# 321 products of the identity with itself at 72 places of the tensor engine's program, in the first three turns of a software-pipelined kernel

## The chip, the cores and the metric

The kernel runs on one core of one Trainium2 chip. The metric is the time of one execution on the device in microseconds (us). Five engines run programs of their own and wait for each other at semaphores: PE (the tensor engine, whose weight loads are shown apart as PEld), DVE (vector), ACT (scalar), POOL (GpSimd) and SP, which issues DMAs.

## The reference

32 sequences of 750 steps with 32 features are cut into 92 patches each, and each patch becomes a vector of 128. Two layers follow, each an attention part and a feed-forward part around residual sums:

```
h = tok(x, W, b)                       # 32 x 92 x 128
h = h + attn0(layernorm(h), ...)       # 2 gated layers, softmax(relu(...)) @ x, two sigmoid gates
h = h + ffn0(layernorm(h), ...)        # product keys: 8 heads, top 16 of 64 + 64 keys, gelu experts
h = h + attn1(layernorm(h), ...)       # with positions, softmax(q k) @ v
h = h + ffn1(layernorm(h), ...)        # 2 shared experts, top 4 of 16 routed experts, gelu
```

All weights and results are float32.

## The kernel before

The 32 sequences are 8 groups of four, 368 tokens each (`G = 8`, `N = 368`), and most steps work on a whole group as 128 partitions by 368 columns, or on its three sub-tiles of 128, 128 and 112 tokens. The order of the work is written out by hand: each step of a group has a due time in **ticks** in one of four tables, `PE_AT`, `ACT_AT`, `DVE_AT` and `POOL_AT`, and group g does it at tick `entry + 496 * g` (`S = 496`, function `due`). Each engine's program is a loop over the ticks that emits what is due, in the fixed order of the `if`s in the loop. Ticks are no time: they only set each engine's order, and the semaphores do the rest. I call 496 ticks a **turn**. A group needs some 1120 ticks, so in the first turn (ticks up to about 520) only group 0 is at work, and with it almost one serial chain; in the second and third turns two groups are, and from the fourth on three, together with the tiles of the routed experts. In the profiled execution the turns begin, at the first transpose of a group's patches, at 14.7, 125.0, 252.1 and 382.2 us.

Names that come up below. On PE, in a group's order: `patch_pieces` (transposes of `xin`), `patch_product` (four products with `wtokT`), `ln_in` and `ln_back` (transposes into and out of a layer norm, whose middle is on DVE, POOL and ACT), `gated` (products with `tw` and `cw`), `score_row`, `first_values`, `first_scores`, `turn_probs`, `probs_times_values`, `gate` (`ffw`, `frw`), `queries` (`wqcT`, `bqc`), `turn_queries` (transposes of `qc`), `half_squares` (`halfones`), `key_scores` (`keysBD`), `expert_input` (`dnT`), `turn_cells`, `slots` (`wcell`, `ecell`), `sums` (one-hot matrices in `hot16`, float16), `experts_up` (`upR`), and from there the second layer. On DVE the search of the best keys and pairs (`MAX8`, `FIND_INDEX8`, `MATCH_REPLACE8`), the one-hot matrices (`hot`), the statistics of the layer norms (`token_stats`, tile `bn`) and the sums of the gated layers.

PE's results lie in eight banks, `bank0` to `bank7`. `DN[1]` is `bank7`: it takes half of the transposed experts once in the setup (tick 261, read by ACT before PE passes `expert_input` of tick 354), and later the transposed tiles of the routed experts (`turn_x`), of which the first is due at tick 1677. The helper `mm` at line 575 issues every plain product, `tr` at line 579 every transpose; in the trace a float32 product is two MATMUL records and a transpose one.

Of the kernel before, what the change touches and what calls it, by code (L numbers as in the profile page):

```python
# [60 lines left out]
for _name, _n in ROWS:  # L61
# [26 lines left out]
FETCH_LAG = 100  # L88
FETCH_PACE = 9
ADD_LAG = 12  # L90
PE_AT = dict(
    patch0=27, patch1=29, product=33, ln_in_a0=41, ln_back_a0=80, gated00=114, gated01=115, gated10=121,
    gated11=130, score_row=154, values_a=165, scores_a=174, turn_probs_a=211, att_a=214, gate0=227, gate1=230,
# [34 lines left out]
def due(at, tick):  # L128
    g, r = divmod(tick - at, S)
    return g if r == 0 and 0 <= g < G else None  # L130
# [65 lines left out]
for _bl in range(NBLK):  # L196
    _t = S * (BLOCKS[_bl][-1] + 2) + SCATTER_START
    for _g in BLOCKS[_bl]:
        for _i in range(XDMAS):
            SCATTER_AT[_t] = (_bl, _g, _i)  # L200
            _t += SCATTER_PACE
    _t = EVAC[RB[RB_BASE[_bl + 1] - 1]] + FETCH_LAG
    for _g in BLOCKS[_bl]:
        for _i in range(XDMAS):
            FETCH_AT[_t] = (_g, _i)
            _t += FETCH_PACE
        _t += ADD_LAG
        ADD_AT[_t] = _g
        _t += ADD_LAG
SETUP_PE_AT, SETUP_ACT_AT, SETUP_DVE_AT, HALVE_AT = {SETUP_PE: 0}, {SETUP_ACT: 0}, {SETUP_DVE: 0}, {HALVE: 0}  # L210
FIRST = min(min(t.values()) for t in (PE_AT, ACT_AT, DVE_AT, POOL_AT))
assert len(SCATTER_AT) == len(FETCH_AT) == G * XDMAS and len(ADD_AT) == G
# [5 lines left out]
def build(nc, a, out):  # L218
    ctx = ExitStack()
    with ctx:  # L220
        def sb(name, shape, dt=F32):
            return ctx.enter_context(nc.sbuf_tensor(name, shape, dt))
# [6 lines left out]
        UP, DN = bank[4:6], bank[6:8]  # L229
# [4 lines left out]
        ident = sb("ident", [128, 128])  # L234
# [226 lines left out]
        def _(sp):  # L461
# [76 lines left out]
            def load_tiles(x):  # L538

                _, bl, _, n = BATCHES[RB[x]]  # L540
                t = XB * (x - RB_BASE[bl])
                after(sp, xt_t, x - 1)
                if t == 0:
                    sp.wait_ge(xs_out, 16 * XDMAS * (BLOCKS[bl][-1] + 1))
                sp.dma_start(xbuf[:, x % 2, 0:n, :],
                             xs_dram[bl % 2][TS * t:TS * (t + n), :].rearrange("(t p) d -> p t d", p=TS)
                             ).then_inc(x_ld[x % 2], 16)

            def keep_tiles(x):

                b = RB[x]
                _, bl, _, n = BATCHES[b]
                t = XB * (x - RB_BASE[bl])
                if t == 0 and bl >= 2:
                    sp.wait_ge(g_in, 16 * XDMAS * (BLOCKS[bl - 2][-1] + 1))
                sp.wait_ge(dn_out, b + 1)
                sp.dma_start(ys_dram[bl % 2][TS * t:TS * (t + n), :].rearrange("(t p) d -> p t d", p=TS),
                             ybuf[:, x % 2, 0:n, :]).then_inc(ys_out[x % 2], 16)
# [14 lines left out]
        def _(pe):  # L573
            def mm(o, lhsT, rhs, start=True, stop=True):
                return pe.matmul(o, lhsT, rhs, start=start, stop=stop)  # L575

            def tr(o, src):
                n = src.shape[0]
                return pe.transpose(o, src, ident[0:n, 0:n])  # L579
# [283 lines left out]
            def turn_comb(g):  # L863
                pe.wait_ge(comb_ready, g + 1)
                if g in LAST:
                    pe.wait_ge(rt_rows, LAST[g] + 1)
                else:
                    pe.wait_ge(ks_out, 9 * min(g + 2, G))
                for s, (o, n) in enumerate(SUBS):
                    ins = tr(B0[0:NE, o:o + n], comb[0:n, g % 2, s, :])  # L870
                ins.then_inc(comb_t, 1)


            def turn_x(x):

                n = BATCHES[RB[x]][3]
                pe.wait_ge(x_ld[x % 2], 16 * (x // 2 + 1))
                after(pe, xt_c, x)
                for i in range(n):
                    ins = tr(DN[1][:, 128 * i:128 * i + 128], xbuf[:, x % 2, i, :])  # L880
                ins.then_inc(xt_t, 1)
# [50 lines left out]
            for tick in range(FIRST, TICKS):  # L932
                def at(name):
                    return due(PE_AT[name], tick)

                def block_at(name):
                    return LAST.get(due(PE_AT[name], tick))

# [77 lines left out]
                    pick(bl)  # L1016
                if (g := at("turn_comb")) is not None:
                    turn_comb(g)
                if (x := TURN_AT.get(tick)) is not None:
                    turn_x(x)  # L1020
                if (k := UP_AT.get(tick)) is not None:
# [180 lines left out]
        def _(ae):  # L1202
# [188 lines left out]
            def gelu(k):  # L1391
                kind, _, t = ITEMS[k][:3]
                ae.wait_ge(ff_up, k + 1)
                after(ae, ff_dn, k - 2)
                if kind == "S":
                    ae.activation(hid[:, k % 3, :, :].rearrange("p f n -> p (f n)")[:, 0:N], UP[k % 2][:, 0:N], ACT.Gelu,
                                  bias=col("b1", FC * t + ITEMS[k][3])).then_inc(ff_gelu, 1)
                    return
                for f in range(FC):
                    bias = wbuf[:, R_OF[k] % RING, 2 * F + f:2 * F + f + 1]  # L1400
                    ins = ae.activation(hid[:, k % 3, f, :], UP[k % 2][:, 128 * f:128 * f + 128], ACT.Gelu, bias=bias)  # L1401
                ins.then_inc(ff_gelu, 1)
# [557 lines left out]
```

## Time and profile before

| | us |
|---|---|
| median of 3 runs | 1353.42 |
| lowest and highest | 1350.69, 1354.23 |
| the profiled execution | 1348.17 |
| its span, first to last instruction | 1346.3 |
| PE busy | 1101.7 (82%) |
| DVE busy | 924.7 (69%) |
| POOL busy | 737.2 (55%) |
| ACT busy | 657.1 (49%) |
| chain that ended last: DVE, PE, POOL | 35%, 29%, 19% |

The shares are means over stages that differ much: PE is busy three to seven tenths in the first tenth of the span and nine tenths later. The row of the granted clock (PEclk) tells how much of its full speed PE had in each fortieth of the span.

### The profile page before, as it was taken

The page shows a single profiled execution, that of the slowest core. Times are in us where ns is not written, and L with a number is a line of the kernel's source. Part 1 is how long each engine was busy: PE and PEld are TensorE (multiplying, and loading weights), DVE is VectorE, ACT ScalarE, POOL GpSimd, SP SyncE. Part 2 cuts the span into 40 slices and gives each one's busy share as a digit, 9 for nine tenths or more (in the row PEclk, how much of TensorE's full clock was granted, in tenths as well). Part 3 has the DMA queues.
Part 4 walks back from the last instruction along what each step waited for, and adds up shares of the span by engine and source line. Part 5 has one row for each costly group of instructions (what it writes and reads, how often), then busy time and mean ns, then how long its engine had stood idle before and what let it go on. Part 6 is the DMA issues. An engine that isn't in the chain of part 4 may idle for free.

```text
span 1346.3 us, 24865 instructions
## 1 busy us (share of the span) xinstructions
PE 1101.7 (82%) x7523; PEld 864.1 (64%) x7523; DVE 924.7 (69%) x5871; ACT 657.1 (49%) x1656; POOL 737.2 (55%) x927
## 2 busy tenths in 40 slices
PE   3567678787788898899887988898978998997992
PEld 2334454565456777677666766777766787986882
DVE  1139986997798778977898599858993699613011
ACT  1233214442534467456644466656544674674561
POOL 1026134511567367146778773347787887666753
PEclk8566559685968898989898989998988999997996
DMA  4600000000002334143314543144146564765792
GB/s 104 184 0 10 3 1 1 12 1 1 1 11 83 110 105 137 41 126 109 92 58 120 152 126 96 57 138 114 57 133 186 162 192 154 239 207 152 246 301 75
DMA packets 96654, 137.91 MB, mean 102 GB/s; under 512 B 9285, under 2 KB 71176, under 8 KB 96520
## 3 DMA queue, kind: packets, MB, share of 16 engines
q0 software_dynamic: 30336, 100.85, 24.3%
q1 hardware_dynamic: 66184, 35.47, 9.4%
q8 instruction: 60, 0.98, 0.3%
q14 instruction: 74, 0.61, 0.2%
HBM read 112.76 MB, written 23.53 MB: 101 GB/s over the span
## 4 chain that ended last, share of the span: by engine, by line
DVE 35%; PE 29%; POOL 19%; issue 7%; ACT 6%; DMA 3%; SPq 0%; POOLq 0%; DVEq 0%; ACTq 0%
PE bank L575 26%; POOL gbuf L1140 5%; DVE idx L1625 4%; POOL wbuf L1164 3%; PE bank L579 3%; POOL xs_dram L1154 3%; DVE idx L1607 3%; DVE sc L1613 3%; DVE hot L1675 3%; DVE cand L1637 2%; DVE top L1619 2%; DVE hot L1682 1%; DMA wbuf<-in_c_experts_dram,wrow 1%; DVE best L1634 1%; DVE cand L1646 1%
## 5 line engine op out<-in xcount | busy, mean ns | idle before, releaser
L1401 ACT ACTIVATE hid<-bank,wbuf 128x128 f32<-128x128 f32 x672 | 192.8, 380 | 73.2 <-PE bank L575 72.8
L575 PE MATMUL bank<-xTs,wbuf 128*128 128x128 f32 x1344 | 197.3, 294 | 8.6 <-DMA wbuf<-in_c_experts_dram,wrow 8.0
L1164 POOL DMA_INDIRECT wbuf<-in_c_experts_dram,wrow x168 | 170.8, 1017 | 59.8 <-issue 33.8
L575 PE MATMUL bank<-wbuf,hid 128*128 128x128 f32 x1344 | 188.6, 286 | 6.7 <-ACT ybuf L1413 5.1
L575 PEld LDWEIGHTS bank<-xTs,wbuf 128*128 128x128 f32 x1344 | 179.0, 206 | 23.0 <-issue 13.9
L575 PEld LDWEIGHTS bank<-wbuf,hid 128*128 128x128 f32 x1344 | 173.0, 201 | 12.9 <-ACT hid L1401 6.3
L1154 POOL DMA_INDIRECT xs_dram<-xtok,slot x96 | 101.7, 1059 | 35.6 <-issue 27.1
L1140 POOL DMA_INDIRECT gbuf<-ys_dram,slot x96 | 94.1, 980 | 46.7 <-issue 39.2
L1804 DVE SCALAR_TENSOR_TENSOR otile<-gbuf,wk,otile 128x128 f32<-128x128 f32 (+1 forms) x96 | 33.2, 400 | 102.6 <-DMA gbuf<-ys_dram,slot 101.8
L1547 DVE BATCH_NORM_STATS2 bn<-bank 128x6 f32<-128x128 f32 (+1 forms) x96 | 22.2, 286 | 103.7 <-PE bank L579 103.3
L1129 POOL TENSOR_TENSOR cw_<-cw_,zr 128x432 f32<-128x432 f32 (+1 forms) x24 | 24.8, 1034 | 97.9 <-DVE zr L1657 97.7
L1625 DVE FIND_INDEX8 idx<-top,sc 128x8 uint16<-128x64 f32 (+1 forms) x384 | 75.1, 217 | 0.0
L1607 DVE FIND_INDEX8 idx<-top,sc 128x8 uint16<-128x64 f32 (+1 forms) x384 | 75.1, 217 | 0.0
L1613 DVE MATCH_REPLACE8 sc<-top,sc 128x64 f32<-128x64 f32 (+1 forms) x384 | 74.9, 209 | 0.0
L575 PEld LDWEIGHTS bank<-hot 96*128 96x128 f16 x1472 | 57.3, 110 | 23.5 <-DVE hot L1682 22.3
L1102 POOL TENSOR_TENSOR inv<-inv,nhalf 128x16 f32<-128x16 f32 (+1 forms) x24 | 70.4, 2934 | 2.0
L575 PE MATMUL bank<-hot 96*128 96x64 f16 x1472 | 59.2, 210 | 13.3 <-DVE hot L1682 13.1
L575 PE MATMUL bank<-keysBD,qnT 128*128 128x256 f32 (+1 forms) x192 | 64.1, 465 | 4.1 <-ACT nrm L1321 2.7
L1675 DVE TENSOR_SCALAR hot<-pi 96x256 f16<-96x256 int16 (+1 forms) x384 | 66.1, 252 | 0.0
L575 PE MATMUL bank<-hnT,dnT 128*128 128x368 f32 x128 | 58.7, 544 | 4.4 <-ACT act L1300 4.4
L1078 POOL TENSOR_TENSOR early<-early,arec 92x368 f32<-92x368 f32 x8 | 6.4, 797 | 101.3 <-DVE arec L1577 101.2
L1085 POOL TENSOR_TENSOR act<-act,blockmask 128x1472 f32<-128x1472 f32 x16 | 52.7, 3296 | 16.5 <-ACT act L1300 16.5
(266 smaller groups left out, 2679.0 us busy)
## 6 DMA issues: line engine op xcount, KB each, us to landing
xbuf<-xs_dram SPq DMA_DIRECT2D x39, 256.0 KB, 4.6
ys_dram<-ybuf SPq DMA_DIRECT2D x39, 256.0 KB, 2.8
xs_dram<-gbuf SPq DMA_DIRECT2D x2, 2432.0 KB, 16.2
xin<-in_x_dram SPq DMA_DIRECT2D x8, 372.0 KB
wbuf<-in_c_experts_dram,wrow POOLq DMA_INDIRECT x168, 5.1
xs_dram<-xtok,slot POOLq DMA_INDIRECT x96
gbuf<-ys_dram,slot POOLq DMA_INDIRECT x96
w<-in_L_ffn_se_w_dram SPq DMA_DIRECT2D x2, 512.0 KB
```

The source lines that it names most:

```text
L575: return pe.matmul(o, lhsT, rhs, start=start, stop=stop)
L579: return pe.transpose(o, src, ident[0:n, 0:n])
L1085: pool.tensor_tensor(v, v, blockmask[:, :].unsqueeze(1).broadcast_to([128, (q1 - q0) * N // 8, 8]), ALU.mult).then_inc(act_masked, 1)
L1102: pool.tensor_tensor(inv[0:n, k % 2, :], inv[0:n, k % 2, :], nhalf[0:n, :], ALU.pow).then_inc(n_inv, 1)
L1140: pool.indirect_dma_start(gbuf[0:n, s, k, :], None, ys_dram[bl % 2], bass.IndirectOffsetOnAxis(slot[0:n, bl % 2, u, k:k + 1], 0)).then_inc ...
L1154: pool.indirect_dma_start(xs_dram[bl % 2], bass.IndirectOffsetOnAxis(slot[0:n, bl % 2, u, k:k + 1], 0), xtok[0:n, g % 2, s, :], None).then ...
L1164: pool.indirect_dma_start(wbuf[:, r % RING, :], None, a["c_experts"], bass.IndirectOffsetOnAxis(wrow[:, bl % 2, t:t + 1], 0)).then_inc(w_i ...
L1401: ins = ae.activation(hid[:, k % 3, f, :], UP[k % 2][:, 128 * f:128 * f + 128], ACT.Gelu, bias=bias)
L1607: ins = dve.max_index(idx[0:n, r, c, 0:8], top[0:n, r, c, 0:8], sc[0:n, r, c, :])
L1613: ins = dve.match_replace(sc[0:n, r, c, :], top[0:n, r, c, 0:8], sc[0:n, r, c, :], TAKEN)
L1625: ins = dve.max_index(idx[0:n, r, c, 8:16], top[0:n, r, c, 8:16], sc[0:n, r, c, :])
L1675: dve.tensor_scalar(ph[:, 0:n // 4, p, :], pi[:, 0:w].rearrange("p (g t) -> p g t", t=8), float(p), None, ALU.is_equal)
```

## The change

A table `FILL` of pairs (tick, n) is added, 72 pairs with 321 products in all, at ticks 28 to 1602. At such a tick PE's loop emits n plain products of the float32 identity `ident` (128 by 128) with itself into the first 128 columns of `bank7`, behind whatever else is due at that tick before `turn_x`. They wait for nothing, signal nothing, and nobody reads what they write. No other engine's program changes.

```
+FILL = [(28, 2), (32, 2), (40, 2), (79, 15), (113, 2), (114, 2), (120, 8), (129, 2), (153, 8), (164, 2), (173, 3),
...
+FILL_AT = {t: i for i, (t, n) in enumerate(FILL)}
...
                 if (g := at("turn_comb")) is not None:
                     turn_comb(g)
+                if (i := FILL_AT.get(tick)) is not None:
+                    for _ in range(FILL[i][1]):
+                        mm(DN[1][:, 0:128], ident[:, :], ident[:, :])
                 if (x := TURN_AT.get(tick)) is not None:
                     turn_x(x)
```

Three places of PE's program. In the rows the tile that is written stands left of the arrow, what is read right of it, then the shape and, in brackets, the semaphores waited for; `bank7<-ident` are the added products. The line numbers of the changed kernel are four higher.

PE in the first turn, the two gated layers of group 0. Before:

```order
L575 MATMUL bank1<-early,tw 128x368 [waits ln_out_A,wts_in]
L575 MATMUL bank1<-early,cw 128x368 [waits hw_act]
L575 MATMUL bank1<-early,tw 128x368 [waits hw_x]
L575 MATMUL bank1<-early,cw 128x368 [waits hw_act]
L575 MATMUL bank1<-early,cols 1x368 [waits hw_x]
```

and with the change:

```order
L579 MATMUL bank7<-ident 128x128 x15
L583 MATMUL bank1<-ident,early 128x128 [waits ln_xn_A]
L583 MATMUL bank1<-ident,early 128x128
L583 MATMUL bank1<-ident,early 128x112
L579 MATMUL bank7<-ident 128x128 x2
L579 MATMUL bank1<-early,tw 128x368 [waits ln_out_A,wts_in]
L579 MATMUL bank7<-ident 128x128 x2
L579 MATMUL bank1<-early,cw 128x368 [waits hw_act]
L579 MATMUL bank7<-ident 128x128 x8
L579 MATMUL bank1<-early,tw 128x368 [waits hw_x]
```

Between any two steps of group 0 that wait, some of the new products stand now, two where the next step waits for ACT alone, 8 to 15 where it waits for several steps on other engines.

PE in the second turn, the sums of group 0's first sub-tile (`hot16`) between the gated layers of group 1. Before:

```order
L575 MATMUL bank1<-early,tw 128x368 [waits ln_out_A]
L575 MATMUL bank1<-early,cw 128x368 [waits hw_act]
L575 MATMUL bank2<-hot16 128x64 [waits q_hot]
L575 MATMUL bank2<-hot16 128x64 x31
L575 MATMUL bank3<-hot16 128x64 x32
```

and with the change:

```order
L579 MATMUL bank1<-early,tw 128x368 [waits ln_out_A]
L579 MATMUL bank7<-ident 128x128 x2
L579 MATMUL bank1<-early,cw 128x368 [waits hw_act]
L579 MATMUL bank7<-ident 128x128 x14
L579 MATMUL bank2<-hot16 128x64 [waits q_hot]
L579 MATMUL bank2<-hot16 128x64 x31
L579 MATMUL bank3<-hot16 128x64 x32
```

Fourteen products stand ahead of the wait for DVE's one-hot matrices.

PE late in the second turn, around the third queries of group 1 (`qc`) and the transposes of group 0's last layer norm (`xtok`), with the change (before, the same rows stand there without the two of `bank7`):

```order
L579 MATMUL bank7<-ident 128x128 x4
L583 MATMUL bank0<-ident,qc 128x112 [waits q_z]
L583 MATMUL bank0<-ident,qc 128x112 x3
L579 MATMUL bank7<-ident 128x128 x13
L579 MATMUL bank1<-hnT,dnT 128x368 [waits in_act,ln_out_A]
L579 MATMUL bank0<-halfones,sqT 112x4 [waits q_out]
L579 MATMUL bank0<-halfones,sqT 112x4 x3
L583 MATMUL bank2<-ident,xtok 128x128 [waits ln_xn_B]
```

The thirteen products are not next to the step that waits for the layer norm: an expert's input product and the half squares, due at the same tick as that step, come between.

## Rows read from the trace of the kernel before

**Rows 1.** The page's slices, each a fortieth of the span, in tenths.

```profile
DVE  1139986997798778977898599858993699613011
...
PEclk8566559685968898989898989998988999997996
```

**Rows 2.** Windows: length; busy us and (instructions) by engine; granted PEclk; DMA share, GB/s.

```profile
24.50:89.30 64.80, 38.24 (x96) 20.75 (x97) 9.46 (x25) 15.40 (x37) 8.81 (x13) 0.50 0.38 106
89.30:137.10 47.80, 33.46 (x104) 18.81 (x103) 42.75 (x361) 17.33 (x32) 26.86 (x36) 0.71 0.03 9
137.10:205.40 68.30, 48.50 (x296) 32.19 (x297) 57.70 (x308) 15.89 (x37) 13.08 (x22) 0.55 0.00 1
205.40:236.10 30.70, 24.55 (x103) 14.36 (x102) 21.60 (x175) 15.86 (x35) 14.60 (x14) 1.00 0.00 1
236.10:301.00 64.90, 51.27 (x290) 37.97 (x290) 60.28 (x418) 28.00 (x61) 22.96 (x41) 0.79 0.02 7
437.70:1346.30 908.60, 786.83 (x6007) 658.51 (x6006) 612.94 (x3834) 509.05 (x1337) 574.32 (x681) 0.93 0.45 137
```

**Rows 3.** The chain of waits, 24.4 to 78.2 us, summed by engine and line.

```profile
by line: PE bank L575 44.6%; PE bank L579 8.6%; issue 4.4%; ACT early L1240 4.3%; ACT early L1222 4.3%; POOL rstd L1071 3.2%; ACT early L1272 2.2%; ACT early L1255 2.1%; DVE early L1558 2.1%; DVE early L1559 2.1%; DVE early L1560 2.1%; POOL
```

**Rows 4.** Timeline of PE: start, us, what, count, [idle before, releaser]; three steps twice.

```profile
17.62 4.43 PE L575 MATMUL bank<-early,wtokT 128*128 128x368 f32 x8 [0.56 <-ACT early L1227]
27.38 0.88 PE L579 MATMUL bank<-ident,early 128*128 128x128 f32 x3 [4.12 <-ACT early L1240]
35.11 1.59 PE L575 MATMUL bank<-early,tw 128*128 128x368 f32 x2 [2.38 <-DVE early L1560]
...
128.63 2.74 PE L575 MATMUL bank<-early,wtokT 128*128 128x368 f32 x8 [0.56 <-ACT early L1227]
...
266.06 0.54 PE L579 MATMUL bank<-ident,early 128*128 128x128 f32 x3 [0.82 <-ACT early L1240]
...
267.68 0.78 PE L575 MATMUL bank<-early,tw 128*128 128x368 f32 x2
```

**Rows 5.** Timeline of PE: 128-column products back to back, at either clock.

```profile
714.45 1.98 PE L575 MATMUL bank<-xTs,wbuf 128*128 128x128 f32 x8
716.22 1.98 PE L575 MATMUL bank<-early,ffw 128*128 128x368 f32 x4
...
1163.43 1.06 PE L575 MATMUL bank<-xTs,wbuf 128*128 128x128 f32 x8
1164.32 1.06 PE L575 MATMUL bank<-wbuf,hid 128*128 128x128 f32 x8
```

**Rows 6.** Timeline of PE at two of the places shown above.

```profile
144.99 3.60 PE L575 MATMUL bank<-hot 96*128 96x64 f16 x64 [1.18 <-DVE hot L1682]
...
243.28 0.80 PE L575 MATMUL bank<-hnT,dnT 128*128 128x368 f32 x2
...
248.60 0.87 PE L579 MATMUL bank<-ident,xtok 128*128 128x128 f32 x3 [2.78 <-ACT xtok L1240]
```

**Rows 7.** Timeline of DVE: four of its waits.

```profile
108.82 2.12 DVE L1601 MAX8 top<-sc 128x8 f32<-128x64 f32 x16 [1.81 <-ACT sc L1329]
...
198.03 0.69 DVE L1589 TENSOR_REDUCE qv<-sq 128x8 f32<-128x512 f32 x1 [1.60 <-ACT sq L1306]
...
214.12 0.69 DVE L1547 BATCH_NORM_STATS2 bn<-bank 128x6 f32<-128x128 f32 x3 [11.62 <-PE bank L579]
...
283.88 0.54 DVE L1558 TENSOR_TENSOR early<-early 128x368 f32<-128x368 f32 x1 [1.81 <-ACT early L1222]
```

**Rows 8.** Windows as in rows 2, around two runs of the one-hot products.

```profile
277.10:280.50 3.40, 3.40 (x66) 3.40 (x64) 2.85 (x19) 0.00 (x0) 1.16 (x1) 0.50 0.00 0
280.50:283.90 3.40, 3.40 (x20) 2.45 (x18) 1.31 (x3) 2.05 (x5) 0.00 (x0) 1.00 0.03 7
...
307.80:311.20 3.40, 3.40 (x61) 3.40 (x59) 3.30 (x32) 0.00 (x0) 0.00 (x0) 0.50 0.03 5
311.20:314.60 3.40, 2.41 (x4) 0.76 (x3) 3.30 (x20) 0.57 (x1) 0.47 (x1) 0.50 0.00 0
```

More of the change, by code:

```diff
@@ L90 @@
 ADD_LAG = 12
+FILL = [(28, 2), (32, 2), (40, 2), (79, 15), (113, 2), (114, 2), (120, 8), (129, 2), (153, 8), (164, 2), (173, 3), (210, 12), (213, 2), (226, 2), (229, 2), (259, 9), (362, 3), (378, 2), (384, 8), (400, 2), (424, 3), (483, 5), (486, 2), (487, 9), (504, 2), (522, 1), (524, 2), (528, 2), (536, 2), (558, 4), (609, 2), (610, 2), (613, 14), (625, 2), (639, 3), (660, 2), (669, 3), (706, 17), (709, 2), (722, 2), (724, 1), (751, 10), (755, 1), (776, 9), (828, 6), (880, 3), (968, 5), (979, 2), (983, 4), (1000, 13), (1024, 2), (1032, 2), (1054, 4), (1071, 3), (1106, 2), (1107, 2), (1202, 8), (1205, 2), (1218, 2), (1220, 5), (1247, 10), (1272, 9), (1324, 6), (1376, 3), (1464, 6), (1475, 2), (1479, 4), (1496, 13), (1520, 2), (1540, 5), (1546, 2), (1602, 2)]
 PE_AT = dict(
@@ L209 @@
         _t += ADD_LAG
+FILL_AT = {t: i for i, (t, n) in enumerate(FILL)}
 SETUP_PE_AT, SETUP_ACT_AT, SETUP_DVE_AT, HALVE_AT = {SETUP_PE: 0}, {SETUP_ACT: 0}, {SETUP_DVE: 0}, {HALVE: 0}
@@ L1018, in _ @@
                     turn_comb(g)
+                if (i := FILL_AT.get(tick)) is not None:
+                    for _ in range(FILL[i][1]):
+                        mm(DN[1][:, 0:128], ident[:, :], ident[:, :])
                 if (x := TURN_AT.get(tick)) is not None:
```

## The prediction, written before the changed kernel ran

> **What bounds the kernel now.** I read four views, in this order. First the page's slices [rows 1]: PE's granted clock is at five to six tenths in many of the first twelve slices and at eight to ten tenths later, and DVE, nearly idle in the first three slices, is at eight or nine tenths in most of those that follow. So the first turns are the ones in which PE runs slowly, and the question is where that is paid for. Windows cut where the clock steps [rows 2] put numbers on it. From 24.5 to 89.3 us it stands at 0.50, the lower of its two levels (1.2 against 2.4 GHz), for all 64.8 us, and PE is busy 38.24 of them, DVE 9.46: one group's serial chain. From 89.3 to 137.1 (0.71) and from 137.1 to 205.4 (0.55) DVE is busy 42.75 of 47.8 and 57.70 of 68.3 us; from 236.1 to 301 (0.79) it is busy 60.28 of 64.9. There DVE sets the pace, and a faster PE can give back only what DVE waits. Behind 437.7 us the clock is at 0.93, and nothing is added there.
>
> Next the chain of waits for 24.4 to 78.2 us [rows 3]: 44.6 + 8.6 = 53.2% of 53.8 us, 28.6 us, is PE itself, all at the low clock. The rest is fixed work on ACT, DVE and POOL between PE's steps. Last, PE's own timeline [rows 4]: each of PE's steps in the first turn follows an idle stretch, 0.56 us behind one ACT step, 2.38 behind three DVE steps, 4.12 behind a layer norm.
>
> **What is added, and its price.** Four products of the same shape (8 records) take 1164.32 - 1163.43 = 0.89 us at the full clock, 0.22 each, and 716.22 - 714.45 = 1.77 at the half clock, 0.44 each [rows 5]. The 321 new ones are therefore 71 us of PE at the full clock, 142 at the half. They cost nothing where PE would have waited anyway. Fifteen stand ahead of the wait of 4.12 us: 3.3 us at the full clock fit, 6.6 at the half don't. Eight stand ahead of one of 2.38: 1.8 fit, 3.5 don't. Two ahead of each 0.56: 0.44 fit, 0.88 don't [rows 4, 5]. So the cover for nearly every place holds if the clock is high, and the counts look too big by half if it is low. But then PE has no idle time left at all, and that is the state in which the clock rose before: in the window before 280.5 us PE was busy 3.40 of 3.40 us, and it stood at 1.00 in the next [rows 8]. A low clock should thus correct itself within a few microseconds, at the price of one overrun of 1 to 3 us.
>
> Three kinds of place don't fit by the rows. Fourteen products (3.1 us) stand ahead of the sums at 144.99, where PE waits only 1.18 us [rows 6]. But the two gated products before it run at the half clock there, 1.59 us each; at the full clock they are 0.78 [rows 4], and with the transposes and slots ahead of them PE comes to this wait some 2 us earlier. The wait is then about 3 us, and the fourteen just fill it; the signal is DVE's and does not move. Thirteen (2.9 us) stand ahead of the product at 243.28, which waits for nothing, while the wait they would fill, 2.78 us, comes two steps later at 248.60 [rows 6]. That product and the half squares are late by 2.9 us, but end before 248.60 all the same, at the full clock, and what needs them on PE comes behind the layer norm's transposes: hidden, and late by about 2 us if the clock is low. The third turn has the same place. Six places with one to five products stand where there is hardly any wait now; together I take 1 us of delay on the path for them.
>
> **What the clock gives back.** The same steps at both clocks [rows 4]: the gated product 1.59 and 0.78 us (0.49), three transposes 0.88 and 0.54 (0.61), the patch product 4.43 and 2.74 (0.62; its first part is before the clock is recorded, and by its length at the half clock). I take 0.56, between them. Part by part:
> - 24.4 to 78.2 us: 28.6 us of PE on the chain times 0.44 is **12.6 us**. Nothing else is late next here: the chain is serial, every other piece is fixed work behind a PE step. Behind it the queries have no fill and PE idles about 4 us for DVE and POOL, so I expect the clock to fall there and take nothing for 78 to 89.
> - 14 to 24.5 us: the patch product would be 1.7 us shorter if the two short waits ahead of it, filled, raise the clock before it. Four new products at the half clock cost some tenths. Half of it: **0.8 us**.
> - Behind 89.3 us I count only what DVE waits for PE [rows 7]. At 108.82 it waits 1.81 us for key scores whose four PE steps ran at the half clock and would be over 3 us shorter: the whole 1.8. Ahead of 198.03 it waits 1.60, and on that path PE's transposes (0.88 us against 0.54 [rows 4]) and its queries, four records with 512 columns, run at the half clock and give over 2 us; both paths into that step get shorter, and I take 2.6, the wait and 1.0 of another just before it. The wait of 11.62 ahead of 214.12 is PE's: transposes of the queries and the experts' sum, at the half clock until 205.4 [rows 2], give 2.0. At 283.88 it waits 1.81, and 0.8 just before, for a long run of PE, in which the one-hot products of 277.1 to 280.5 and what leads up to them stand at 0.50 [rows 8]; at the full clock it would be over 3 us shorter, so both waits go: 2.6. In the third turn the waits of 198.03 and 214.12 come again 130 us later, for 4.5 together. Four short ones (152.9, 261.9, 414 and 417 us) add 3.0. The sum is 16.5. The clock won't be high throughout, since stretches without fill remain, and the fills on no wait cost the 1 us: I take three quarters, **12.3 us**.
>
> Sum: 12.6 + 0.8 + 12.3 = 25.7 us. The profiled execution took 1348.2 us, so it would be 1322.5. It lay 5.2 us below the median of its kernel's runs, so I put the median of the changed kernel at 1353.4 - 25.7 = 1327.7, and predict **1327**. I see nothing in the rest of the program that would take it back. From the fourth turn on all engines work by the same order, only earlier; DMA is all but idle between 89 and 301 us, with shares of 0.00 to 0.03 [rows 2], so no load is waited for that could now be late.
>
> **The rivals.**
> *A, the products don't move the clock and cost their time: slower.* The place is the first turn, 24.5 to 89.3 us, and it decides if the clock stays at 0.50 there. Then 13 places with 69 products take 69 x 0.44 = 30.5 us, against 64.8 - 38.24 = 26.6 us of idle time [rows 2], of which some 7 are at steps without fill: 11 us late on a serial chain. In the later turns the other 246 take 109 us against 54 of idle time in the windows to 301 us and about half as much behind them; DVE hides most, and a third of the excess, some 10 to 17 us, comes through. That is 1353 + 11 + 14 = 1378. For it speaks that all of these products are the identity on itself, nearly all zeros, and that two runs of one-hot products, also nearly all zeros, filled their windows alike with PE busy 3.40 of 3.40, yet the clock rose after one (280.5 to 283.9 at 1.00) and not after the other (311.2 to 314.6 at 0.50) [rows 8]. Against it: the one did rise, and the new ones are full-height, full-width float32 products like those that run at 1.00 later. Chance 0.07.
> *B, only the first turn gains.* DVE's waits are short, several of them together with another wait that lies close behind, and the fills that don't fit eat the rest: 13.4 us and nothing else, 1340. The 85 to 94% that DVE is busy in those windows [rows 2] speak for it, the two waits of 11 us against it. Chance 0.13.
> *C, no change.* The clock rises late and falls at each layer norm, and gain and overruns cancel: 1353. Chance 0.04.
> *D, all slow work is paid back.* If PE's order, not DVE, held the later turns back, each busy microsecond at the half clock would return 0.44: 38.2, and of the next windows 0.58 x 33.5, 0.9 x 48.5 and 0.42 x 51.3 at that clock, 123 us in all to 301 us, times 0.44 is 54 [rows 2]; that gives 1299. DVE's busy time is against it. Chance 0.05. Beside it stands a rule of the Trainium skill ("TensorE: Matmul & The Clock Gate", section "Terms"): the penalty of the throttle is the throttled time times the part of the clock that is lacking. By it the same windows, 181 us at half clock, would return 91 us, 1262. The trace does not agree for the first of them, where 64.8 us at 0.50 hold only 28.6 + a few us of PE on the chain [rows 2, 3].
>
> **How the numbers follow.** The forecast's own case, a gain of 15 to 38 us, has 0.71: 38 is the first turn's 13.4 with the whole 16.5 and 8 more from 78 to 89 us and from the fourth turn; 15 is the first turn at 10 and the rest at a third. The range has to leave out no more than 0.2: it takes in the forecast's case and most of B, 1312 to 1344, and leaves out A, C and D (0.16). Faster by over 0.3% (4 us, about what a measurement of this kernel can tell from no change) are the forecast, B and D: 0.89. Within it 0.04, slower 0.07.
>
> **What would show it.** In the profile after, the windows of the first turn should stand at 0.8 to 1.0 up to the queries, the gated products at 0.8 us, and the wait ahead of the transposes behind the first layer norm should be under 1 us with the new products in it. The second turn should begin near 111 us instead of 125, the fourth near 357 instead of 382, and the distance from there to the end should be as before. It is wrong if the clock stays at 0.50 under the new products, if steps behind a fill start later than their releaser allows, or if DVE's waits are gone and the turns still have their old length.

## The result, and the profile after

The changed kernel took 1327.84 us, the median of 4 runs (1327.05, 1327.75, 1327.92 and 1338.5), against 1352.06 for the kernel before (4 runs, 1346.17 to 1354.23). The medians differ by 24.2 us. The ratio is 0.984, with a 95% interval from 0.980 to 0.988; it takes in the run of 1338.5 and says 1.6%, some 21.5 us. The profiled execution after took 1327.05 us with a span of 1325.2, against 1348.2 and 1346.3 before; within this pair of profiles the gain is 21.1 us, and that is what the traces below have to add up to.

The page after, the same slices as in [rows 1], the chain's sum by engine (before: DVE 35%, PE 29%, POOL 19%) and the group of the new products (two records each):

```profile
DVE  1259959995999499949996799868983799413011
...
PEclk9978989888987999999889989998988999997996
...
DVE 42%; PE 22%; POOL 19%; issue 8%; ACT 4%; DMA 4%; SPq 1%; POOLq 0%; DVEq 0%; ACTq 0%
...
L579 PE MATMUL bank<-ident 128*128 128x128 f32 x642 | 93.3, 295 | 0.0
```

The fives and sixes of the clock in the first twelve slices are gone. PE has left part of the chain to DVE. The new products were busy 93.3 us, and the idle time just before them is 0.0: they wait for no engine.

The windows after, cut at the long steps of its clock (the means of 0.96 and 0.91 hold short low stretches), with the columns of [rows 2]:

```profile
18.70:25.50 6.80, 6.32 (x44) 5.22 (x42) 5.30 (x17) 0.57 (x1) 2.12 (x6) 1.00 0.37 96
25.50:28.90 3.40, 1.22 (x8) 1.06 (x9) 0.00 (x0) 1.62 (x4) 0.67 (x2) 1.00 0.31 96
28.90:32.30 3.40, 3.40 (x10) 2.22 (x10) 0.00 (x0) 0.57 (x1) 0.00 (x0) 0.50 0.14 23
32.30:63.10 30.80, 24.94 (x165) 19.58 (x164) 7.30 (x19) 8.91 (x23) 2.32 (x5) 1.00 0.72 208
63.10:80.10 17.00, 10.85 (x24) 6.27 (x25) 2.17 (x6) 4.30 (x10) 5.02 (x4) 0.50 0.00 0
80.10:125.00 44.90, 36.37 (x198) 26.66 (x197) 41.67 (x351) 17.33 (x32) 26.02 (x36) 0.96 0.03 10
125.00:182.50 57.50, 44.49 (x371) 35.96 (x371) 55.89 (x313) 13.87 (x35) 12.14 (x21) 0.91 0.00 1
182.50:189.30 6.80, 6.59 (x73) 6.59 (x74) 2.60 (x5) 0.57 (x1) 1.83 (x2) 0.50 0.01 2
...
437.70:1325.20 887.50, 767.02 (x5845) 640.42 (x5843) 594.32 (x3739) 499.37 (x1312) 571.51 (x671) 0.93 0.45 138
```

Where [rows 2] had 64.8 us at 0.50 in one piece, two pieces are left: 3.4 us from 28.9, and 17 us from 63.1, the queries, which have no fill (so not every wait of group 0's steps was given products). Behind 437.7 the clock is the 0.93 of before.

The timeline of PE after, with the columns of [rows 4]:

```profile
17.37 3.30 PE L579 MATMUL bank<-early,wtokT 128*128 128x368 f32 x8
...
21.72 3.51 PE L579 MATMUL bank<-ident 128*128 128x128 f32 x30
27.50 0.54 PE L583 MATMUL bank<-ident,early 128*128 128x128 f32 x3 [2.27 <-ACT early L1247]
...
28.68 1.34 PE L579 MATMUL bank<-early,tw 128*128 128x368 f32 x2 [0.19 <-ACT early L1257]
...
30.68 1.60 PE L579 MATMUL bank<-early,cw 128*128 128x368 f32 x2
...
34.66 0.89 PE L579 MATMUL bank<-early,tw 128*128 128x368 f32 x2 [0.51 <-DVE early L1567]
...
62.13 0.54 PE L583 MATMUL bank<-ident,early 128*128 128x128 f32 x3 [2.38 <-ACT early L1247]
63.22 2.07 PE L579 MATMUL bank<-wqcT,hnT 128*128 128x512 f32 x2 [0.56 <-ACT hnT L1257]
65.22 2.07 PE L579 MATMUL bank<-bqc,ones 1*128 1x512 f32 x2
...
113.01 0.49 PE L583 MATMUL bank<-ident,xin 93*128 93x93 f32 x4
...
131.71 3.29 PE L579 MATMUL bank<-ident 128*128 128x128 f32 x28
134.84 2.03 PE L579 MATMUL bank<-hot 96*128 96x64 f16 x64
...
182.71 3.17 PE L579 MATMUL bank<-hot 96*128 96x64 f16 x56 [0.28 <-DVE hot L1689]
185.69 2.91 PE L579 MATMUL bank<-ident 128*128 128x128 f32 x12
188.40 1.06 PE L583 MATMUL bank<-ident,qc 128*128 128x128 f32 x4
...
361.57 0.86 PE L583 MATMUL bank<-ident,xin 93*128 93x93 f32 x4
```

Four things stand here. The patch product is 3.30 us where it was 4.43, and yet the transposes behind the first layer norm start at 27.50, not earlier than the 27.38 of before. The wait ahead of them is still 2.27 us, since the 15 new products ended some 2.3 us ahead of it, and the next two gated products are slow (1.34 and 1.60); the one after them is 0.89. The queries at 63.22 and 65.22 take 2.07 us each, as before. The second turn begins with the transposes of `xin` at 113.01, the fourth at 361.57; before they were at 124.99 and 382.18. And at 185.69 six of the new products take 2.91 us at the half clock ahead of the transposes of `qc`. Before, PE waited 1.03 us at this place:

```profile
201.50 1.12 PE L579 MATMUL bank<-ident,qc 128*128 128x128 f32 x4 [1.03 <-DVE qc L1594]
```

DVE after, the steps that [rows 7] show (the first two rows: why the statistics were no earlier; that of 185.83: what the transposes of `qc` had to wait for):

```profile
23.25 0.26 DVE L1533 TENSOR_SCALAR merge<-merge 108x192 f16<-108x192 f32 x1
23.42 0.69 DVE L1554 BATCH_NORM_STATS2 bn<-bank 128x6 f32<-128x128 f32 x3
...
97.72 2.11 DVE L1608 MAX8 top<-sc 128x8 f32<-128x64 f32 x16
...
185.83 0.69 DVE L1601 TENSOR_TENSOR qc<-bank,qr 128x512 f32<-128x512 f32 x1 [2.04 <-POOL qr L1100]
...
199.38 0.69 DVE L1554 BATCH_NORM_STATS2 bn<-bank 128x6 f32<-128x128 f32 x3 [11.80 <-PE bank L583]
...
266.13 0.53 DVE L1565 TENSOR_TENSOR early<-early 128x368 f32<-128x368 f32 x1
```

The waits of 1.81 us at 108.82 and 283.88 are gone. That of 11.62 at 214.12 is there still, with 11.80: DVE had done `qc` at 186.52 (185.83 + 0.69), but PE came to its transposes at 188.40, 1.9 us late behind its own six products.

The same instruction of DVE in both traces tells how far ahead the changed kernel is at each place:

| instruction, us before | after minus before, us | of it since the row above |
|---|---|---|
| 33.36, first gate of group 0 | -0.45 | |
| 49.65 | -4.66 | 4.2 |
| 64.25 | -8.51 | 3.9 |
| 77.16, `qc` | -9.20 | 0.7 |
| 108.82, wait 1.81 gone | -11.09 | 1.9 |
| 152.87, wait 1.11 gone | -12.37 | 1.3 |
| 198.03, wait 1.60 now 0.45 | -14.93 | 2.6 |
| 214.12, wait 11.62 now 11.80 | -14.7 | -0.2 |
| 283.88, wait 1.81 gone | -17.74 | 3.0 |
| 328.55 | -18.72 | 1.0 |
| 344.24 | -19.70 | 1.0 |
| 417.44, waits before it gone | -22.91 | 3.2 |
| last instruction | -21.1 | -1.8 |

9.2 us come from the first turn and some 12 from behind it.

### The profile page after: what moved, and what is told of

Same layout as the page of the kernel before. It is cut to its first block, busy times and chain, and to the rows that moved or that the text cites. A ratio compares the mean times of both kernels' runs of the same rounds, so it can differ in the third digit from the quotient of the medians.

```text
span 1325.2 us, 26149 instructions
## 1 busy us (share of the span) xinstructions
PE 1117.3 (84%) x8165; PEld 909.0 (69%) x8165; DVE 925.5 (70%) x5871; ACT 657.9 (50%) x1656; POOL 743.3 (56%) x927
## 4 chain that ended last, share of the span: by engine, by line
DVE 42%; PE 22%; POOL 19%; issue 8%; ACT 4%; DMA 4%; SPq 1%; POOLq 0%; DVEq 0%; ACTq 0%
PE bank L579 20%; POOL gbuf L1147 5%; POOL xs_dram L1161 4%; POOL wbuf L1171 4%; DVE idx L1632 4%; DVE sc L1620 3%; DVE idx L1614 3%; DVE hot L1682 3%; DVE cand L1644 2%; DVE top L1626 2%; DMA wbuf<-in_c_experts_dram,wrow 2%; PE bank L583 2%; DVE hot L1689 2%; DVE cand L1653 2%; DVE best L1641 2%
## 5 line engine op out<-in xcount | busy, mean ns | idle before, releaser
L1171 POOL DMA_INDIRECT wbuf<-in_c_experts_dram,wrow x168 | 175.6, 1045 | 59.7 <-issue 34.9
L579 PEld LDWEIGHTS bank<-xTs,wbuf 128*128 128x128 f32 x1344 | 176.7, 204 | 23.4 <-issue 16.5
L1161 POOL DMA_INDIRECT xs_dram<-xtok,slot x96 | 104.6, 1090 | 35.5 <-issue 27.2
L579 PEld LDWEIGHTS bank<-ident 128*128 128x128 f32 x642 | 88.7, 210 | 10.2 <-issue 4.9
L579 PE MATMUL bank<-ident 128*128 128x128 f32 x642 | 93.3, 295 | 0.0
L579 PE MATMUL bank<-keysBD,qnT 128*128 128x256 f32 (+1 forms) x192 | 60.8, 446 | 4.0 <-ACT nrm L1328 2.4
L579 PEld LDWEIGHTS bank<-hot 96*128 96x128 f16 x1472 | 50.3, 103 | 20.0 <-DVE hot L1689 17.6
L579 PE MATMUL bank<-hot 96*128 96x64 f16 x1472 | 51.8, 200 | 13.3 <-DVE hot L1689 13.2
```

Source lines behind the costliest of these rows:

```text
L1161: pool.indirect_dma_start(xs_dram[bl % 2], bass.IndirectOffsetOnAxis(slot[0:n, bl % 2, u, k:k + 1], 0), xtok[0:n, g % 2, s, :], None).then ...
L1171: pool.indirect_dma_start(wbuf[:, r % RING, :], None, a["c_experts"], bass.IndirectOffsetOnAxis(wrow[:, bl % 2, t:t + 1], 0)).then_inc(w_i ...
```

## The experiments

The kernels differ from the changed one by the lines shown. The gain of each is told by its ratio to the kernel before, run on the same chip. Turn lengths go from the `xin` transposes of one turn to those of the next, in the profiled execution of each:

| | first turn | second | third | sum |
|---|---|---|---|---|
| before | 110.31 | 127.07 | 130.12 | 367.50 |
| changed | 98.76 | 124.31 | 124.25 | 347.32 |
| `e1_first_turn` | 100.12 | 127.61 | 133.06 | 360.79 |
| `e5_later_turns` | 108.75 | 122.32 | 128.61 | 359.68 |
| `e7_queries` | 91.54 | 124.33 | 124.27 | 340.14 |
| `e8_double` | 103.57 | 125.13 | 124.67 | 353.37 |
| `e11_both` | 91.81 | 124.31 | 124.17 | 340.29 |

**One part alone: the first turn.**

```
+FILL = [(t, n) for t, n in FILL if t < 300]
```

> Only the products due before tick 300 stand (16 places, 75 products). Theory: the gain is the shorter real work of PE at the full clock, part by part, and what the first turn wins up to its queries stays until the end. In the changed kernel DVE was 9.2 us early at 77 us against 21 at the end, so this kernel is 8 to 11 us below the kernel before, 1341 to 1344, with the clock of 80 to 300 us as in the kernel before (about 0.7) and the second turn beginning near 116 us. Rival B (only the first turn gains): as fast as with all 321, 1328. Rival: early gains are lost again in the later turns, since DVE sets their pace: under 4 us, 1348 or more.

1341.25 us, the median of 8 runs, against 1350.38: ratio 0.993 (0.991 to 0.995), a gain of 9.1 us. Its first turn is 10.2 us shorter than before, its second 0.5 and its third 2.9 longer. Beside the trace of before DVE is 9.0 us ahead at its step of 77.16, 2.9 at that of 417.44 and 7.2 at the end. So the expectation that the early gain simply stays was right for the total and not on the way there; no run shows why it sank and came back.

**The other part alone: behind the first turn.**

```
+FILL = [(t, n) for t, n in FILL if t > 300]
```

> Only the products due behind tick 300 stand (56 places, 246 products). Theory: the parts add up, since each stretch pays for itself: the first turn's products alone gave 9 us, all of them 21.5, so these give 10 to 14 us, 1336 to 1341, with 0.50 in 24.5 to 77 us and about 0.9 behind it. Rival B (behind the first turn DVE hides whatever PE gains): within 4 us of the kernel before, 1347 or more.

1335.44 us against 1350.23: ratio 0.989 (0.986 to 0.992), 14.8 us. Up to the queries the first turn is as slow as before, with the clock at 0.55 in the window from 24.5 to 77 us, which reads here

```profile
24.50:77.00 52.50, 30.23 (x78) 15.05 (x76) 8.30 (x25) 11.62 (x29) 3.86 (x9) 0.55 0.46 132
```

The two parts, 9.1 and 14.8 us, add up to 23.9, beside the 24.2 of both together. In the traces they don't add up on the way: by the table of turns the parts save 6.7 and 7.8 us by the fourth turn, both together 20.2. That the totals match is thus not shown to come from the same stretches. But rival B, that the first turn alone gains, falls: this run gains without the first turn, and by their ratios the changed kernel is some 12 us below `e1_first_turn`.

In this run the clock was at the full level where the changed kernel had it at 0.50, around the six products ahead of the transposes of `qc`:

```profile
195.68 1.58 PE L580 MATMUL bank<-ident 128*128 128x128 f32 x12
198.24 0.66 PE L584 MATMUL bank<-ident,qc 128*128 128x128 f32 x4 [0.97 <-DVE qc L1602]
...
209.48 0.69 DVE L1555 BATCH_NORM_STATS2 bn<-bank 128x6 f32<-128x128 f32 x3 [10.24 <-PE bank L584]
```

There they took 1.58 us and held nothing up, and DVE's long wait was 10.24 us instead of 11.62.

**The same instructions, less of the array.** Each product writes 4 columns instead of 128.

```
-                        mm(DN[1][:, 0:128], ident[:, :], ident[:, :])
+                        mm(DN[1][:, 0:4], ident[:, :], ident[:, 0:4])
```

> The same 321 products at the same places, with 4 columns instead of 128: same instructions and weight loads, almost no columns streamed. Theory: what counts is the work in the array, so the clock stays at 0.50 in 24.5 to 89 us and the time is that of the kernel before, within 4 us, 1348 to 1356. Rival (weight loads, or instructions as such, keep the clock up or the queue filled): near the changed kernel, 1326 to 1332.

1373.02 us against 1350.38: ratio 1.018 (1.014 to 1.022), 22.6 us slower. The window and one of the fills ahead of a gated product:

```profile
24.50:77.00 52.50, 50.15 (x206) 41.63 (x206) 7.88 (x24) 11.17 (x28) 3.86 (x9) 0.54 0.46 131
```

```profile
33.30 3.41 PE L579 MATMUL bank<-ident 128*128 128x4 f32 x16
36.57 1.57 PE L579 MATMUL bank<-early,tw 128*128 128x368 f32 x2
```

PE is busy 50.15 of 52.5 us and the clock is at 0.54: being busy is not what raised it. Eight of these products take 3.27 us from the first to the next step, 0.41 each, hardly less than the 0.44 of a full one at that clock [rows 5], though they write a thirty-second of it: PE's weight loads are busy 41.63 us of the window. That part I had missed, and with it the time, 1373 instead of 1348 to 1356. The change's cost without its gain is rival A as it would have been, and A's price (25 us) was near it.

**The full width, one row.** The identity's first row alone with itself.

```
+                        mm(DN[1][:, 0:128], ident[0:1, :], ident[0:1, :])
```

> The same 321 products over one row (partition) of the identity instead of 128: all 128 columns streamed, as long as before, 1 of the 128 rows of the array used. In the changed kernel the clock fell after two stretches in which PE was busy 94% and 79% and most of it was products with one row (ones). Theory: such products count little for the clock; it stays low and the fills cost their time, as with 4 columns, 1365 to 1380. Rival: only the streamed columns count, as the changed kernel, 1326 to 1332.

1391.85 us against 1350.23: ratio 1.032 (1.029 to 1.035), 41.6 us slower, and 12 us more than I expected at most.

```profile
24.50:77.00 52.50, 52.50 (x189) 38.95 (x187) 7.30 (x19) 9.54 (x24) 2.34 (x5) 0.52 0.45 131
```

PE is busy for the whole window, 52.50 of 52.50 us, on products of full width, and the clock stays at 0.52. Neither columns without rows nor, in the run before, rows without columns raised it. (My reason for the run was read wrongly: in the two stretches named above, of which one is 179.1 to 182.5 us, one-row products are under half of PE's busy time, there 1.12 of 2.71 us.)

**Other data: zeros.** Both operands are an array of zeros.

```
+        zeros = sb("zeros", [128, 128])
...
+            pool.memset(zeros[:, :], 0.0)
...
+                        mm(DN[1][:, 0:128], zeros[:, :], zeros[:, :])
```

> The same products with a tile of zeros in place of the identity on both sides; PE waits once, ahead of the first, for the memset. Theory: the clock follows how long the array is busy, not the data: as the changed kernel, 1326 to 1332, clock 0.83 or more in 24.5 to 77 us. Rival (what A was about: products of zeros don't count as work): the clock stays at 0.50 in the first turn and the products cost their time, 1360 to 1385.

1328.47 us against 1350.38: ratio 0.984 (0.980 to 0.988), the changed kernel's own, at the same mean clock over the span, 0.919, and the same 0.83 from 24.5 to 77 us. What the numbers are makes no difference that can be measured.

**Another operation: transposes.** Two transposes of the identity in place of each product.

```
+                        for half in range(2):
+                            tr(DN[1][:, 0:128], ident[:, :])
```

> Each new product becomes two transposes of the identity, one record each, of the same length together. Theory: as the changed kernel, 1326 to 1332. Rival, by the Trainium skill (TensorE: Matmul & The Clock Gate, section Part 4: PE-mode transpose), where transposes don't count as busy for the clock: it stays at 0.50 through the first turn and the fills overrun, 1360 to 1385.

1324.73 us against 1350.38: ratio 0.982 (0.979 to 0.986). The mean clock over the span is 0.921 and that of the window

```profile
24.50:77.00 52.50, 37.71 (x205) 26.11 (x204) 9.47 (x25) 14.82 (x36) 6.39 (x13) 0.83 0.46 132
```

0.83, as in the changed kernel. Transposes raise the clock as products do. The Trainium skill ("TensorE: Matmul & The Clock Gate", section "Part 4: PE-mode transpose") says that transposes don't count as activity of the engine for its clock; by it this kernel would have been slower than before. The run says otherwise, and the measurement decides.

**Fill for what was left: the queries.** 36 more products at five places of the first turn, around the queries and behind them (below tick 400 all fills write another bank, `UP[1]`, whose columns nobody needs there).

```
+FILL = sorted(FILL + [(280, 10), (288, 2), (332, 17), (339, 6), (350, 1)])
...
+                        mm((UP[1] if tick < 400 else DN[1])[:, 0:128], ident[:, :], ident[:, :])
```

> The changed kernel with 36 more products at five places of the first turn around the first queries (ticks 280, 288, 332, 339, 350), where it has none and its clock fell at 63 us and rose at 80. Those due before tick 400 write to bank5 instead, as bank7 holds the setup's transposes there. Theory: the clock stays up through the queries, their transposes, half squares and key scores, which were 9.5 us of PE at the half clock: 3 to 5 us less than the changed kernel, 1323 to 1325, and the second turn begins at 108 to 110 us. Rival: the wait ahead of the query transposes is DVE's and POOL's, and what PE gains before it is waited for again: under 1 us.

1318.40 us against 1350.23: ratio 0.976 (0.973 to 0.980), 31.8 us. The window and the queries:

```profile
24.50:77.00 52.50, 47.09 (x304) 36.95 (x304) 10.90 (x38) 17.41 (x40) 8.88 (x13) 1.00 0.46 132
```

```profile
62.10 1.13 PE L580 MATMUL bank<-wqcT,hnT 128*128 128x512 f32 x2
63.16 1.12 PE L580 MATMUL bank<-bqc,ones 1*128 1x512 f32 x2
64.21 4.06 PE L580 MATMUL bank<-ident 128*128 128x128 f32 x34
68.42 0.66 PE L584 MATMUL bank<-ident,qc 128*128 128x128 f32 x4
```

The clock is at 1.00 all through. The queries take 2.25 us instead of 4.14, and the transposes of `qc` start at 68.42 instead of 71.43. DVE is 5.85 us ahead of the changed kernel at its step of 81 us; 1.1 of it was there at 32.9 us, where in this run the clock did not fall at 28.9. The first turn is 7.2 us shorter, and the second and third as long as in the changed kernel, so the gain is kept whole. It is more than the 3 to 5 us expected. Between the two profiles 9.3 us went (spans 1315.9 and 1325.2): 5.9 of them are there from 81 us on, and most of the rest comes behind 1080 us, where both programs are the same, and isn't shown to be the 36 products' work.

**The centring off the way.** As `e7_queries`, and DVE's setup of the query weights (`wqcT`, `bqc`, `merge16`) stands behind the first layer norm's statistics instead of ahead of them.

```
+            def centre():
+                dve.wait_ge(setup_pe, 3)
+                set_link(dve.tensor_copy(wqcT[:, :], B2[:, :]))
...
+                dve.sem_inc(setup_v, 1)
+                dve.tensor_scalar(merge16[:, :, :], merge[:, :, :], 1.0 / WSCALE, None, ALU.mult)
...
+                if tick == 100:
+                    centre()
```

> The kernel with products around the first queries, and DVE's setup (the centring of the query weights and biases, 4 us) moved behind the statistics of the first layer norm. Theory: in the changed kernel the patch product was 1.1 us shorter, but the layer norm behind it did not start earlier, because DVE was still at this setup; that is what was late next. With it moved DVE's statistics start at 22 instead of 23.4 us and the whole is 1 to 2 us faster. Rival (the layer norm's middle waits for POOL or a DMA too): statistics no earlier, same time.

1319.15 us against 1352.35: ratio 0.975 (0.972 to 0.978). DVE's timeline:

```profile
22.09 0.69 DVE L1556 BATCH_NORM_STATS2 bn<-bank 128x6 f32<-128x128 f32 x3 [3.24 <-PE bank L584]
```

The statistics start at 22.09, 1.33 us before those of the changed kernel, and now wait for PE: the setup was what came last there. DVE's first gated sum starts at 30.87 instead of 31.78 in `e7_queries`. In the total this 0.9 us can't be told from nothing, so the 1 to 2 us expected were not seen.

**All fills doubled.** 642 products.

```
+FILL = [(t, 2 * n) for t, n in FILL]
```

> Each count doubled, 642 products. Theory: the counts of the changed kernel fill most of each wait, so another 321 find little room: at 0.22 us each they take 72 us, of which the first turn pays some 10 and the later ones a third of 55: 1350 to 1365, with the clock at 0.95 or more. Rival (waits much longer than the fills): under 5 us more than the changed kernel.

1333.68 us against 1350.23: ratio 0.989 (0.986 to 0.992). That is still a gain of 16.6 us, some 6 less than with 321. I had far too much here. Beside the changed kernel DVE is 1.7 us late at its first statistics and 8.8 at its step of 58 us, so 7.1 us came between, as expected for a serial chain. The rest is hardly the products' doing: in this execution the first `xin` transposes, ahead of which no product stands, are 3.4 us late already. By the table, which counts from them, the first turn is 4.8 us longer, the second 0.8 and the third 0.4; these 6.0 are what the medians differ by, 5.8. Twice the products hold the clock in the same window at 0.94, and between 240 and 437 us at 0.96 against 0.89. The other 246 extra products, 54 us at the full clock, lie behind DVE's work or are paid for by the higher clock; the two were not told apart.

**Fills in turns four to ten.** As `e7_queries`, with 218 more products at 20 places where PE waits behind tick 1676.

```
+FILL = FILL + [(1676, 30), (1743, 4), (1992, 11), (2101, 10), (2212, 8), (2488, 11), (2597, 4), (2668, 22),
...
```

> The kernel with products around the first queries, and another 218 at 20 places of the fourth to the tenth turn where PE waited 0.7 to 7.9 us in its profile, while bank7 is free. Theory: the same mechanism at a smaller stake, since the clock is at 0.93 there already and DVE and POOL hold much of the chain: 2 to 8 us less than without them, 1311 to 1317. Rival: the waits of these turns move from run to run, and the fills collide with the routed experts' products: 3 or more us slower.

1316.15 us against 1352.35: ratio 0.973 (0.970 to 0.977), beside the 0.976 of `e7_queries` no difference that can be told. The mean clock goes from 0.933 to 0.950. DVE is 2.5 to 4.7 us earlier between 1080 and 1260 us, but the ends are alike (spans 1315.8 and 1315.9). Their pages show where it went; the group of the output's sums, `e7_queries` and then `e9_all_turns`:

```profile
L1812 DVE SCALAR_TENSOR_TENSOR otile<-gbuf,wk,otile 128x128 f32<-128x128 f32 (+1 forms) x96 | 33.2, 400 | 101.3 <-DMA gbuf<-ys_dram,slot 100.4
```

```profile
L1813 DVE SCALAR_TENSOR_TENSOR otile<-gbuf,wk,otile 128x128 f32<-128x128 f32 (+1 forms) x96 | 33.2, 401 | 106.4 <-DMA gbuf<-ys_dram,slot 105.5
```

DVE waits 5 us longer for the gathers of the results: the lead of up to 4.7 us (at 1100 us) went into waits for DMA at the end.

**All three together:** the fills of `e9_all_turns` and the setup of `e10_centre`.

> Both of the former together. Theory: the gains add up, 3 to 10 us less than with the products around the first queries alone, 1309 to 1316. Rival: as the slower of the two.

1311.03 us (5 runs, 1308.27 to 1320.31) against 1352.35: ratio 0.971 (0.967 to 0.975), 41 us. It is the lowest median of the study. Its first three turns are as long as those of `e7_queries`. Which of the other two parts brings the 5 to 7 us that its median lies below `e9_all_turns` and `e7_queries` is not settled: each by itself showed nothing measurable, and the intervals overlap.

## Why the prediction was right, and which of its steps were not

The forecast of 1327, its sign and its main mechanism hold, and several of its terms don't: the medians differ by 24.2 us, and 25.7 was forecast. That the two numbers lie so close is in part luck, though: by the ratio it is 21.5. The sum was made against the profiled execution, and between the two profiles only 21.1 us went. The other 3 us are in the runs: the profiled execution of before lay below its median, as the prediction said, and that of after did not lie as far below its own.

- **The clock follows the new products: held.** 0.96 to 1.00 in most windows of the first turn instead of 0.50. That they are nearly all zeros, the doubt in rival A, doesn't matter (`e3_zeros`). That the gain comes by way of the clock is shown by `e2_thin` and `e6_one_row`, which keep the instructions at the same 72 places and lose the clock: 22.6 and 41.6 us slower than before.
- **First turn, 13.4 us in two terms (12.6 and 0.8): mis-sized; 9.2 measured** up to the `qc` step. The missing 4.2 us are in three places. The term of 0.8 failed: the patch product ended 1.4 us earlier, but what was late next was DVE's setup, which stands right ahead of the statistics, so these began at 23.42 instead of 23.30 (0.9 us, of which 0.25 because the setup itself began later in this execution; `e10_centre` shows the rest by moving the setup away). The 15 products take 3.3 us of a wait that was 4.12 and had grown by those 1.4: 2.27 us of it stayed unfilled; the clock fell from 28.9 to 32.3, and two gated products took 1.34 and 1.60 us instead of 0.78 (1.4 us). The sign asked for in the prediction, a wait of under 1 us there, failed. That the unfilled wait made the clock fall is not shown: in `e9_all_turns` 2.70 us stayed unfilled at this place and it did not fall. And the 12.6 counted the queries at 72.42 to 76.5 as if filled, while their fill ended before them, behind another wait of 2.38 us: 4.14 us instead of 2.25 (1.9 us; `e7_queries` gets them back). I had written that the clock would fall behind the queries; it fell ahead of them.
- **A low clock corrects itself at the price of one overrun: held at one place with fill** (28.9 to 32.3), **not without fill** (63.1 to 80.1), **and dearer than it seemed at a third.** From 182.5 to 189.3 there is fill, the six products of 185.69, and the overrun of 1.9 us falls on the path.
- **Behind the first turn, 16.5 us of waits, three quarters of it: 12.3 forecast, 11.9 measured.** Term by term: 1.8 at 108.82 was 1.9; 2.6 at 198.03 was 2.6; 2.6 at 283.88 was 2.5 with the short wait ahead of it; the four short ones were 5.0 instead of 3.0. The 2.0 at 214.12 failed: its wait is 11.80 us. The clock is at 0.50 from 182.5 to 189.3, over the one-hot products and the six new ones behind them; these take 2.91 us, and PE comes 1.9 us late to the transposes of `qc`, which eats what the experts' products gained (5.16 us instead of 6.59). The prediction had put no term for this overrun. In `e5_later_turns`, at the full clock, the same place gave 1.4 us. The third turn's 4.5 were 2.0. 13.7 us had come by 417 us, and 1.8 were given back up to the end. That 11.9 lies so near 12.3 is luck too: terms missed both ways, and the factor of three quarters stood for other losses.
- **The fills on doubtful places: held.** The fourteen ahead of the sums overran (131.71 to 134.84, the sums without a wait and some 1.1 us late by DVE's steps beside them) and no step of DVE was later for it; the thirteen ahead of 243.28 were hidden. The overrun that did cost, ahead of the transposes of `qc`, was at none of the places that the prediction doubted. `e8_double` says how far the cover goes: twice everything costs the first turn 4.8 us by the table of turns (7.1 by DVE's steps) and the next two 1.2.
- **The turns.** The second began at 113.01, forecast 111; the fourth at 361.57, forecast 357. From there to the end it took 963.6 us, against 964.1 before: as forecast.
- **The rivals.** A's outcome, products that cost time and don't raise the clock, is what `e2_thin` ran into; the changed kernel did not. B falls by `e5_later_turns`. C falls by the result, whose interval doesn't reach 1. D, 1299 us, would have needed PE to be the bound in the later turns; DVE's busy time spoke against it and the shift of DVE's own steps bears it out. Most of the time at the half clock was not on the chain: by the mean clocks of the two profiles, 0.855 over 1346.3 us and 0.919 over 1325.2, some 390 us were at that level before and 215 after, and 21.1 us came back. The Trainium skill's rule ("TensorE: Matmul & The Clock Gate", section "Terms"), half of the throttled time here, would make 88 us of the difference, an estimate; the traces don't agree.

## What to carry to other kernels

Where a serial stretch leaves PE idle between short steps and its granted clock is at the lower level, dummy products of full height and width in the waits can pay for themselves; count the gain by PE's time on the chain alone, and the engine that is busiest elsewhere by its waits alone. Size each fill for the wait as it will be once the steps ahead of it are faster, and ahead of a step on the path also by its length at the lower clock (six products were 1.58 us or 2.91, and the second held up the path); look for the steps without fill. Beside an engine that sets the pace too many products cost little, on a serial chain most of their excess; and once PE is fast, look for what ends last next, here DVE's setup at the start (moving it away was not measurable in the total) and the gathers at the end.

## What the runs showed of the hardware that I had not expected

- The clock didn't follow PE's busy time. With PE busy 50.15 and 52.50 of 52.5 us it was 0.54 and 0.52, on products with 4 columns or one row; with PE busy 38.24 of 64.8 us it had been 0.50 before, and with full products and 47.09 of 52.5 it was 1.00. With zeros or transposes in place of the products it was 0.83 from 24.5 to 77 us, as with the identity.
- Products with 4 columns cost nearly what full ones do, 0.41 against 0.44 us at the lower clock, and one-row products of full width no less: eight of them took 39.94 - 36.23 = 3.71 us in `e6_one_row`, 0.46 each.
- Where the clock falls differs between kernels that are alike up to there. At 28.9 us it fell in the changed kernel, and within 0.3 us of it in `e3_zeros` and `e4_transposes`; in `e7_queries`, with the same instructions until then but for the bank that the fills write, it didn't, 1.1 us of difference. The bank is not the reason: `e1_first_turn` has the changed kernel's instructions there, bank included, and kept the clock at 1.00. Nor does the length of the unfilled wait decide it alone, 2.27 us in the changed kernel and 0.78 in `e1_first_turn`, for `e9_all_turns` waited longer and kept the clock too:

```profile
26.87 0.54 PE L585 MATMUL bank<-ident,early 128*128 128x128 f32 x3 [2.70 <-ACT early L1249]
27.25 0.62 PE L581 MATMUL bank<-ident 128*128 128x128 f32 x4
28.06 0.86 PE L581 MATMUL bank<-early,tw 128*128 128x368 f32 x2 [0.19 <-ACT early L1259]
```

  What decides it stays open. One of the changed kernel's four runs took 1338.5 us at a mean clock of 0.912 instead of 0.919 to 0.922; it has no profile, so whether this is why stays open too.
